# DLRM tower: pair products one sample per matmul in four column strips, with one copy a round and a deeper gather ring

### Which function is being tuned?

```python
e = jnp.stack([tbl_0[ids[:, 0]], ..., tbl_26[ids[:, 26]]], axis=1)   # (2048, 27, 128)
interactions = jnp.einsum('bfd,bgd->bfg', e, e)
flat_interactions = interactions[:, _TRIU_I, _TRIU_J]                # 351 per sample
z = jnp.concatenate([e.reshape(B, -1), flat_interactions], axis=1)
h = jnp.concatenate([z, dense_ctx], axis=1)                          # 3823 wide
h = jnp.maximum(h @ W_top1 + b_top1, 0.0)                            # 512
h = jnp.maximum(h @ W_top2 + b_top2, 0.0)                            # 256
y = h @ W_top3
```

### Which lines change?

The feature rows in `emb` lie 27 columns apart instead of 32. A round has one call for each of its 32 samples: 32 weight columns, of which the last 5 are the next sample's, by 27 moving columns, with the result in one of four 32-row strips of PSUM and the blocks of a strip side by side. VectorE copies a round in one instruction and ScalarE no longer takes part. Rounds 2 and 3 use the second part of the two product banks, in the last tile too. The context rows are no longer reordered, and the gather ring has 8 slots. Hunks that only rename a semaphore or drop its declaration are left out below.

```diff
--- before.py
+++ after.py
@@ -48,11 +48,11 @@
 
     FEATS = 3
     GROUPS = NF // FEATS
-    RING = 6
+    RING = 8
     SPLIT = 3
     SLOT = 32
     ROWS_Q = P // 4
-    HALVES = 2
+    QUARTERS = 4
     ROUNDS = 4
     BLOCKS = ROWS_Q // ROUNDS
     WRAP = DELTAS
@@ -128,7 +128,8 @@
         idx = sb("idx", [P, TILES, NF], I32)
         fetch_ids_sb = sb("fetch_ids_sb", [TILES, P], I32)
         gathered = sb("gathered", [P, RING, FEATS, D])
-        emb = [sb(f"emb_{k}", [P, P, SLOT]) for k in range(2)]
+        emb = [sb(f"emb_{k}", [P, P * NF + SLOT - NF]) for k in range(2)]
+        emb_rows = [e[:, 0:P * NF].rearrange("p (b f) -> p b f", f=NF) for e in emb]
         emb_high = sb("emb_high", [P, SPLIT, FEATS, P], F32R)
         emb_low = sb("emb_low", [P, SPLIT, FEATS, P], F32R)
         emb_high_f32 = emb_high[:].bitcast(F32)
@@ -251,10 +249,10 @@
             return bass.AP(products, first * (ROWS_Q + 1),
                            [[WIDE * ROWS_Q, P], [ROWS_Q + 1, rows], [ROWS_Q, DELTAS]])
 
-        def round_products(t, r):
-
-            bank = last_prod_bank[r] if t == LAST else p_prod[:, r % 2, :]
-            return bank[:, 0:BLOCKS * 2 * NF].rearrange("p (k u c) -> p u c k", u=2, c=NF)
+        def round_products(r):
+
+            first = r // 2 * BLOCKS * NF
+            return p_prod[:, r % 2, first:first + BLOCKS * NF]
 
         def round_columns(r):
             return prod[:, :, r * BLOCKS:(r + 1) * BLOCKS]
@@ -370,14 +368,14 @@
                 wait(act, group_used, t * GROUPS)
                 nc.scalar.activation(next_high[:], next_bank_of(t), ACT.Copy).then_inc(next_high_done, 1)
                 wait(act, round_done, t * ROUNDS)
-                nc.scalar.activation(emb[(t + 1) % 2][:, :, PICKED], next_bank_of(t), ACT.Copy).then_inc(next_copied, 1)
+                nc.scalar.activation(emb_rows[(t + 1) % 2][:, :, PICKED], next_bank_of(t), ACT.Copy).then_inc(next_copied, 1)
 
             def copy_whole(t, g):
                 if g == 0:
                     wait(act, round_done, (t - 1) * ROUNDS)
                 f0 = g * FEATS
                 n = feats_in(t, g)
-                nc.scalar.activation(emb[t % 2][:, :, f0:f0 + n].rearrange("p b f -> p f b"),
+                nc.scalar.activation(emb_rows[t % 2][:, :, f0:f0 + n].rearrange("p b f -> p f b"),
                                      bank_of(t, g)[:, 0:n, :], ACT.Copy).then_inc(group_copied, 1)
 
             def group_copies(t, g):
@@ -394,12 +392,6 @@
                 if g == GROUPS - 1 and picks_start(t):
                     copy_next(t)
 
-            def copy_first(t, r):
-
-                act.wait_ge(round_done, t * ROUNDS + r + 1)
-                wait(act, rows_done, 2 * t)
-                nc.scalar.activation(round_columns(r), round_products(t, r)[:, 0], ACT.Copy).then_inc(first_copied, 1)
-
             def pairs_high(t):
                 act.wait_ge(pairs_transposed, t + 1)
                 wait(act, hid1_done, t)
@@ -444,11 +436,6 @@
             group_copies(0, 0)
             group_copies(0, 1)
             for k, (t, n) in enumerate(ORDER):
-                if n in (0, 1, 2, 3) and 1 <= t < LAST:
-                    copy_first(t - 1, n)
-                if t == LAST and n in (0, 1, 2):
-                    for r in {0: (0, 1), 1: (2,), 2: (3,)}[n]:
-                        copy_first(t - 1, r)
                 if k + 2 < len(ORDER):
                     ahead_t, ahead = ORDER[k + 2]
                     if (ahead_t, ahead) == (LAST, GROUPS - 2):
@@ -469,8 +456,6 @@
                     load_ctx(t + 1)
                 if n == 7 and t < LAST and picks_start(t + 1):
                     load_pick_ids(t + 1)
-            for r in range(ROUNDS):
-                copy_first(LAST, r)
             last_place_pairs(LAST)
             last_pairs_high(LAST)
             last_relu1(LAST)
@@ -510,16 +495,16 @@
                 nc.vector.tensor_tensor(emb_low[:, s % SPLIT, 0:n, :], bank_of(t, g)[:, 0:n, :],
                                         emb_high_f32[:, s % SPLIT, 0:n, :], ALU.subtract).then_inc(group_low_done, 1)
 
-            def copy_second(t, r):
-
-                dve.wait_ge(first_copied, t * ROUNDS + r + 1)
-                for h in range(HALVES):
-                    rows = slice((2 * h + 1) * SLOT, (2 * h + 2) * SLOT)
-                    nc.vector.tensor_copy(round_columns(r)[rows], round_products(t, r)[rows, 1]).then_inc(second_copied, 1)
+            def copy_round(t, r):
+
+                dve.wait_ge(round_done, t * ROUNDS + r + 1)
+                wait(dve, rows_done, 2 * t)
+                nc.vector.tensor_copy(round_columns(r), round_products(r).rearrange("p (k c) -> p c k", c=NF)).then_inc(
+                    round_copied, 1)
 
             def products_to_rows(t):
 
-                dve.wait_ge(second_copied, (t + 1) * ROUNDS * HALVES)
+                dve.wait_ge(round_copied, (t + 1) * ROUNDS)
                 wait(dve, pairs_placed, t)
                 nc.vector.transpose(products[:, 0:NF - 1, :], prod[:, 1:NF, :]).then_inc(rows_done, 1)
                 nc.vector.transpose(products[:, NF - 1:WIDE, :], prod[:, 0:WRAP, :]).then_inc(rows_done, 1)
@@ -596,18 +581,18 @@
                                                accum_out=y[:, t:t + 1]).then_inc(y_ready, 1)
 
             for e in emb:
-                nc.vector.memset(e[:, :, NF:SLOT], 0.0).then_inc(zeroed, 1)
+                nc.vector.memset(e[:, P * NF:], 0.0).then_inc(zeroed, 1)
             dve.wait_ge(zeroed, 2)
             group_low(0, 0)
             group_low(0, 1)
             for k, (t, n) in enumerate(ORDER):
                 if n in (0, 1, 2, 3) and 1 <= t < LAST:
-                    copy_second(t - 1, n)
+                    copy_round(t - 1, n)
                 if n == 3 and 1 <= t < LAST:
                     products_to_rows(t - 1)
                 if t == LAST and n in (0, 1, 2):
                     for r in {0: (0, 1), 1: (2,), 2: (3,)}[n]:
-                        copy_second(t - 1, r)
+                        copy_round(t - 1, r)
                     if n == 2:
                         products_to_rows(t - 1)
                 if k + 2 < len(ORDER):
@@ -633,7 +618,7 @@
                 if n == "pairs" and t < LAST:
                     copy_hid1(t - 1)
             for r in range(ROUNDS):
-                copy_second(LAST, r)
+                copy_round(LAST, r)
             last_products_to_rows(LAST)
             layer3(LAST - 1)
             last_pairs_low(LAST)
@@ -686,18 +671,13 @@
                     last = nc.tensor.transpose(bank_of(t, g)[:, FETCHED % FEATS, :], fetched[:, n % 2, :], identity[:])
                 last.then_inc(group_transposed, 1)
 
-            def by_sample(columns):
-
-                return columns.rearrange("p (h k u) -> p h u k", h=HALVES, u=2)
-
             def transpose_pairs(t):
 
                 pe.wait_ge(pairs_placed, t + 1)
                 pe.wait_ge(ctx_used, t + 1)
                 wait_for_bank(t + 1, "pairs")
                 for c in range(3):
-                    last = nc.tensor.transpose(by_sample(bank_of(t + 1, "pairs")[0:K_PAIR, c, :]), chunk_columns(c),
-                                               identity[:])
+                    last = nc.tensor.transpose(bank_of(t + 1, "pairs")[0:K_PAIR, c, :], chunk_columns(c), identity[:])
                 last.then_inc(pairs_transposed, 1)
 
             def last_transpose_pairs(t, chunks):
@@ -705,8 +685,7 @@
                     pe.wait_ge(last_placed, 2 + c)
                     if c == 0:
                         pe.wait_ge(group_low_done, t * GROUPS + GROUPS - 1)
-                    nc.tensor.transpose(by_sample(last_pairs_bank[c][0:K_PAIR, :]), chunk_columns(c),
-                                        identity[:]).then_inc(pairs_transposed, 1)
+                    nc.tensor.transpose(last_pairs_bank[c][0:K_PAIR, :], chunk_columns(c), identity[:]).then_inc(pairs_transposed, 1)
 
             def three_passes(dst, high, low, w_high, w_low, start, stop):
                 nc.tensor.matmul(dst, high, w_high, start=start, stop=False)
@@ -770,20 +749,13 @@
 
                 if r == 0:
                     pe.wait_ge(group_copied, (t + 1) * GROUPS)
-                if t == LAST and r == 2:
-                    pe.wait_ge(hid1_copied, LAST)
-                elif t == LAST and r == 3:
-                    pe.wait_ge(hid1_relu_done, LAST * C1)
-                else:
-                    wait(pe, second_copied, (t * ROUNDS + r - 1) * HALVES)
-                bank = last_prod_bank[r] if t == LAST else p_prod[:, r % 2, :]
+                wait(pe, round_copied, t * ROUNDS + r - 1)
                 for j in range(BLOCKS):
-                    for h in range(HALVES):
-                        b = h * 2 * ROWS_Q + 2 * (r * BLOCKS + j)
-                        x = emb[t % 2][:, b:b + 2, :]
-                        last = nc.tensor.matmul(
-                            bank[h * 2 * SLOT:(h + 1) * 2 * SLOT, j * 2 * NF:(j + 1) * 2 * NF],
```

(15 more changed lines are left out.)

### What did one profiled run look like?

One profiled execution on the slowest core, in us unless ns is written; L12 is line 12 of the kernel. 1 busy time (PEld: TensorE's weight loads), 2 busy tenths in 40 slices (PEclk: granted clock), 3 DMA queues, 4 the chain that ended last, 5 costly groups with the idle time before them and its releaser, 6 DMA issues.

```text
span 553.0 us, 12824 instructions
## 1 busy us (share of the span) xinstructions
PE 516.2 (93%) x4337; PEld 424.1 (77%) x4337; DVE 246.8 (45%) x501; ACT 256.7 (46%) x504; POOL 397.2 (72%) x415
## 2 busy tenths in 40 slices
PE   0666999999999999999999999999999999999996
PEld 0555788888788887888778887887878887788884
DVE  3564453625245342534435352543426353362544
ACT  3664555354353535435353543545453453533542
POOL 6777777777777777777777777777777777777700
PEclk9987999999999999999999999999999999999999
DMA  7896222222222222222222222222221222221100
GB/s 177 256 249 192 54 57 64 55 55 55 64 57 54 56 55 64 55 53 57 64 57 53 53 55 67 57 52 57 56 64 49 54 54 64 53 54 54 53 6 2
DMA packets 26553, 38.82 MB, mean 70 GB/s; under 512 B 12510, under 2 KB 16078, under 8 KB 26488
## 3 DMA queue, kind: packets, MB, share of 16 engines
q0 software_dynamic: 13152, 26.96, 19.1%
q1 hardware_dynamic: 10410, 9.95, 6.0%
q10 hardware_dynamic: 2926, 1.09, 0.8%
HBM read 37.96 MB, written 0.01 MB: 69 GB/s over the span
## 4 chain that ended last, share of the span: by engine, by line
PE 66%; POOL 18%; DMA 7%; issue 7%; ACT 1%; DVE 1%; DVEq 0%; SPq 0%; ACTq 0%
POOL gathered L331 18%; PE p_hid L712 15%; PE p_hid L714 15%; PE p_hid L713 14%; PE p_prod L784 10%; PE p_group L682 7%; DMA gathered<-tbl_dram,idx 4%; DMA w_stage<-w_dense_dram 2%; PE p_group L669 2%; PE p_group L670 2%; PE p_hid_t L749 1%; ACT emb L380 1%; PE p_group L699 1%; DVE w_low L495 0%; DMA idx<-ids_dram 0%
## 5 line engine op out<-in xcount | busy, mean ns | idle before, releaser
L331 POOL DMA_INDIRECT gathered<-tbl_dram,idx x411 | 397.0, 966 | 127.5 <-issue 116.5
L712 PE MATMUL p_hid<-w_high,emb_high 128*128 128x512 f32 x424 | 180.6, 426 | 0.0
L714 PE MATMUL p_hid<-w_high,emb_low 128*128 128x512 f32 x424 | 168.2, 397 | 0.0
L713 PE MATMUL p_hid<-w_low,emb_high 128*128 128x512 f32 x424 | 166.8, 393 | 0.0
L510 DVE TENSOR_TENSOR emb_low<-p_group,emb_high 128x384 fp32r<-128x384 f32 x144 | 79.2, 550 | 153.4 <-ACT emb L380 152.9
L365 ACT ACTIVATE emb_high<-p_group 128x384 fp32r<-128x384 f32 x144 | 69.9, 485 | 155.8 <-PE p_group L682 138.0
L380 ACT ACTIVATE emb<-p_group 128x384 f32<-128x384 f32 x144 | 124.0, 862 | 0.0
L682 PE MATMUL p_group<-identity,gathered 128*128 128x128 f32 x411 | 72.8, 284 | 27.0 <-DMA gathered<-tbl_dram,idx 26.9
L714 PEld LDWEIGHTS p_hid<-w_high,emb_low 128*128 128x128 f32 x424 | 80.3, 189 | 19.0
L713 PEld LDWEIGHTS p_hid<-w_low,emb_high 128*128 128x128 f32 x424 | 81.1, 191 | 12.6
L712 PEld LDWEIGHTS p_hid<-w_high,emb_high 128*128 128x128 f32 x424 | 80.7, 190 | 12.1
(11 more groups left out here) (86 smaller groups left out, 368.2 us busy)
## 6 DMA issues: line engine op xcount, KB each, us to landing
fetched<-tbl_dram SPq DMA_DIRECT2D x640, 0.5 KB
w_stage<-w_dense_dram SPq DMA_DIRECT2D x27, 256.0 KB, 4.3
gathered<-tbl_dram,idx POOLq DMA_INDIRECT x411
pick_ids<-ids_rows_dram ACTq DMA_DIRECT2D x7, 125.0 KB
w_stage<-w_pairs_dram SPq DMA_DIRECT2D x3, 252.0 KB
w_stage<-w_dram SPq DMA_DIRECT2D x2, 256.0 KB, 3.8
w_stage<-tbl_dram SPq DMA_DIRECT2D x2, 250.0 KB
ctx_sb<-ctx_rows_dram ACTq DMA_DIRECT2D x14, 13.5 KB, 1.8
```

Source lines behind the costliest of these rows:

```text
L331: pool.indirect_dma_start(gathered[:, slot, k, :], None, tables[f], bass.IndirectOffsetOnAxis(ap=idx[:, t, f:f + 1], axis=0),).then_inc(gr ...
L712: nc.tensor.matmul(dst, high, w_high, start=start, stop=False)
L713: nc.tensor.matmul(dst, high, w_low, start=False, stop=False)
L714: return nc.tensor.matmul(dst, low, w_high, start=False, stop=stop)
```

### How long did it take before?

| what | value |
|---|---|
| time, median of 3 runs | 555.46 us (554.86 to 556.06) |
| the profiled execution's own time | 554.93 us |
| its span in the profile | 553.0 us |
| TensorE (PE) busy | 516.2 us, 93% |
| TensorE weight loads (PEld) busy | 424.1 us, 77% |
| VectorE (DVE) busy | 246.8 us, 45% |
| ScalarE (ACT) busy | 256.7 us, 46% |
| GpSimd (POOL) busy | 397.2 us, 72% |

### Faster or slower?

The kernel now needs 0.56% more time.

The changed kernel took 557.42 us (median of 31 runs) against 554.88 us before (31 runs). The ratio is 1.0056, with an interval of 1.0042 to 1.0070: slower, by 2.5 us as the medians have it and by 3.1 us as the ratio has it. The profiled execution took 558.34 us, 0.9 us above the median, with a span of 556.3 us; the one of before took 554.93 us, at its median.

What follows compares the result with a forecast made beforehand. The prediction took TensorE to bound the kernel where the change acts. From 555.5 us it added 18 us for longer product rounds and took off 7 us (ring 6, copies about 1), giving 566 us, range 547 to 593 us.

Steps and rivals of the forecast that it cites:

- the forecast side: Whole kernel: slower by over 0.2%, given a chance of 0.65; faster by over 0.2% had 0.28, within 0.2% 0.07.
- TensorE as the bound: Where the change acts, TensorE was taken as the limit: busy 34.00 of 34 us in one stretch, GpSimd following closely.
- The spacing of the small matmuls: Product rounds on TensorE: 64 instructions at 19 ns make 1.2 us, 0.3 us more a round, adding 18 us over 64 rounds.
- A floor of 25 ns: Product rounds on TensorE: instruction spacing of about 25 ns can't be undercut, so 64 rounds add 43 us.
- The slower rival: Product rounds on TensorE: spacing stays at about 25 ns, time nears 590 us; no chance of its own given.
- The ring: Gather ring of 8 slots: gathers run ahead, returning 6 us from 8.5 us of ring waits and some TensorE idle time.
- The copies: Product copies: ScalarE's part and one of two 382 ns VectorE copies go; both engines half idle, about 1 us saved at the end.

### Why was the prediction wrong?

The forecast was 566 us, slower, against a measured 557.4 us. The time lies in the range and on the forecast side, but the forecast change (10.5 us) was three to four times the measured one (2.5 to 3.1 us). The side was luck: it was forecast because TensorE would need more time for the products, and it needed less.

The main cause: TensorE became faster by about 0.35 us a round, but the indirect gathers on GpSimd pace the kernel, and the last of them ended 4.56 us later. It is late because more gathers begin inside VectorE's one-hot comparisons, which stretch them: 6.6 us in all against 1.6 us before. The remaining work behind the last gather got only 1.26 us shorter: without the stop of 2.26 us among the last matmuls it would have been 3.5 us. With the comparisons cut to an eighth from tile 4 on, the changed kernel took 553.3 us and the kernel before 553.0 us; of the loss of 0.56% some 0.1% was left.

Point by point:

- **TensorE as the bound.** This is the step that failed. The prediction read 34.00 us of busy time in 34 us and took TensorE as the limit. But such stretches alternated with ones in which it waited for gathers: six waits of 0.3 to 1.8 us between 148 and 470 us, one in every second tile. An engine that catches up with its supplier that often is already at the supplier's pace, and gets nothing for working faster: its waits for gathers after 54 us rose from 5.1 to 22.4 us. With two gathers a tile left out the change brought 15.4 us (548.0 to 532.6 us); with all gathers it brought a loss.
- **The spacing of the small matmuls.** The estimate was 19 ns for each of the 64 matmuls of a round, which gave +18 us. This term had the wrong sign: a round took about 0.7 us instead of 1.07 us, 11 ns for each. TensorE's busy time fell by 16.5 us, and with two gathers a tile left out the change took 15.4 us off the kernel. The sum also had a slip: the new 1.2 us were set against the 0.93 us of the last tile's rounds, while 60 of the 64 rounds held TensorE for 1.07 us, so 19 ns would have given about 10 us. The 29 ns of the wider matmuls in two strips were taken as partly a fixed cost; they fell to less than half as weights, columns and strips all changed, and which of the three did it was not separated.
- **A floor of 25 ns.** The slower rival, 590 us, rested on a floor of 25 ns. With the second layer's matmuls moved between the second and the third round of the last tile, the 128 small matmuls ahead of them left TensorE free for the next one after 1.24 us, 9.7 ns each. The Trainium skill, TensorE: Matmul & The Clock Gate, section "Wait — 56ns, not 53.3ns?", states that start-to-start never drops below about 25 ns. These traces disagree, for matmuls spread over four column strips.
- **The ring.** The prediction let the deeper ring return 6 us of the 8.5 us that it read as ring waits. There was nothing to return: these were 28 pauses of at most 0.3 us between two gathers, as long as the ordinary ones. With 6 slots the changed kernel kept its ratio of 1.0056.
- **The copies.** The work taken off VectorE and ScalarE (27 and 12 us) was rightly seen to be off the path. The 1 us that it was to save at the end did not come: behind the last round it took 15.9 us before and 16.0 us after, as TensorE was busy with layer 1 there. ScalarE's copy into rows of 27 columns takes 941 ns instead of 862 ns. It shows in the tail, where TensorE waits 1.00 us for it instead of 0.86 us.
- **Gathers beside VectorE.** The prediction did not see that a gather's length depends on what VectorE does when it starts. A gather beginning at 299.72 us, inside a comparison that lasted until 300.72 us, took 1.82 us instead of 0.94 us: it lost 0.88 us of the 1.00 us that was left. One that had begun 0.03 us before the comparison (298.62 us in the kernel before) was not touched. The Trainium skill, SBUF — State Buffer, section "Who interferes with whom", states that a VectorE instruction with two SBUF inputs contends with a GpSimd instruction that reads SBUF. The trace agrees: the comparison has both inputs in SBUF, and long gathers also coincide with `hid_low` (0.68 us, both inputs in SBUF).
- **The stop in the last tile.** Not foreseen. Four rounds in a row stood still for 2.26 us in the middle of the third. With the second layer's 12 longer matmuls between the second and the third round the stop was 0.62 us and the ratio 1.0017. The cause was not shown: in five traces TensorE goes on 1.2 to 1.5 us after a block of 16,384 bytes on the instruction queue has landed, which fits a short supply of instructions. The Trainium skill, Runtime: NRT & Kernel Launch, section "Instruction fetch mechanics", says that instructions are refilled in blocks of 16 KiB and the cost of a block's edge is mostly hidden. The traces agree on the size of a block; if the supply is the cause, the cost was not hidden here.

What stays open: why gathers begin inside the comparisons after the change. In the kernel before a gather started within 0.03 us of the first comparison in seven of seven tiles, which looks fixed rather than chance, but what ties the two was not found; in the changed kernel the offset varies. Two more profiles of the changed kernel's kind, with the ring at 6 slots and with the second layer moved, had 5.6 and 7.2 us of stretch, and the kernel before with two gathers a tile left out had 5.4 us. So the added instructions are not needed for it. A kernel with the comparisons moved was not tried.

### What carries over to other kernels?

When an engine is over 90% busy but still waits now and then for the same supplier, compare the supplier's stream, its count times its period, with the span before counting on a faster engine: 411 gathers x 1.25 us were 514 of 553 us here, and the 3 us ahead of the first, the 28 us behind the last and some 8 us of stretched gathers are the rest. Then look at what lengthens the supplier's own operations, since only that, and the work behind its last one, moves the end. Read a long row of tiny matmuls for stops that no semaphore explains.

### What was not expected of the hardware?

- Matmuls of 32 weight columns by 27 moving columns, spread over four column strips, ran at 10 to 11 ns each, against 29 ns for 64 by 54 in two strips.
- An indirect gather that starts while VectorE compares two SBUF operands is stretched nearly to the end of that operation: 0.88 us for 1.00 us left, and 0.36 us for 0.48 us. One already under way kept its 0.94 us in the kernel before and the changed one, and took at most 1.07 us in the other runs.
- 182 of 256 such matmuls ran, then TensorE stopped for 2.26 us in the changed kernel, and for 1.9 to 2.1 us at the same place in three variants of it (comparisons cut, two gathers a tile left out, ring of 6), which kept the four rounds together.
- One VectorE copy of 128 partitions by 216 took 383 ns, the same as one of 32 partitions by 216 (382 ns).
